# A patch-embedding buffer ordered by pairs of patches, copied by ScalarE alone in twelve pieces per group

### Which function is being tuned?

```python
# x: (64, 3, 224, 224) float32; 8 x 8 patches of 28 x 28 pixels; hidden size 128
patches = X.reshape(B, C, 8, 28, 8, 28)
patches = patches.transpose(0, 2, 4, 1, 3, 5).reshape(B, 64, C * 28 * 28)
tokens = jnp.einsum('bpi,hi->bph', patches, W) + b
tokens = jnp.concatenate([cls, tokens], axis=1) * pos_embed
...
h = h + slice_attention(layernorm(h))
h = h + routed_ffn(layernorm(h))      # attention, top-1 of 8 experts
```

### Which lines change?

Another order of the dense buffer, and other copies into it.

`xd` changes from [step, patch] to [pair of patches, step, patch of the pair]. A matmul's 256 columns are then 128 runs of two neighbouring elements, 42 elements apart. Before, one group took eight copies on DVE (two or three steps of 256 patches each) and three on ACT (28 partitions x 7 steps x 256 patches), group 0 having all of its copies on ACT. After, all are on ACT: for each channel's block of 7 steps four pieces, two of 96 partitions and two of 28, each for half the patches, 64 pairs x 2 x 7 = 896 elements a partition. The innermost run of a piece reads 7 neighbouring pixels and writes every second element. The last six pieces of a group are made in slots 0 to 4 of the group's own body, the first six in slots 4 to 7 of the body before. One semaphore counts all pieces.

```diff
-    T_AT = [4, 6]
+    PIECES = 4
+    X_AT = {0: ((0, 1, 2), (0, 1, 3)), 1: ((0, 2, 0),), 2: ((0, 2, 1),), 3: ((0, 2, 2),), 4: ((0, 2, 3), (1, 0, 0)),
+            5: ((1, 0, 1),), 6: ((1, 0, 2), (1, 0, 3)), 7: ((1, 1, 0), (1, 1, 1))}
...
-        xd = sb("xd", [T128, STEPS, GI * NPP])
+        xd = sb("xd", [T128, GI * NPP // 2, STEPS, 2])
...
         def load_pixels(eng, g, p, zeroed=None):
             if g >= 2:
-                eng.wait_ge(s_xm0, 8)
-                upto(eng, s_xm, 8, g - 3)
-                upto(eng, s_xq, C, g - 2)
+                upto(eng, s_xq, C * PIECES, g - 2)
...
         # TensorE, patch_products
-                    if s == s0:
-                        if g == 0:
-                            pe.wait_ge(s_xm0, slot + 1)
-                        upto(pe, s_xm, 8, g - 1, slot + 1)
                     if s == s0 or s % TAIL == 0:
-                        upto(pe, s_xq, C, g, s // TAIL + 1)
-                    mm = nc.tensor.matmul(ps_t[:, 0:GI * NPP], w_tok[0:KP, s, :], xd[0:KP, s, :],
+                        upto(pe, s_xq, C * PIECES, g, (s // TAIL + 1) * PIECES)
+                    mm = nc.tensor.matmul(ps_t[:, 0:GI * NPP], w_tok[0:KP, s, :], xd[0:KP, :, s, :],
                                           start=(s == 0), stop=(s == STEPS - 1))
...
         # ScalarE
-            def pixel_tail(g, c):
-                if c == 0:
+            def pixel_columns(g, c, k):
+                if c == 0 and k == 0:
                     act.wait_ge(s_x[g % 2], (g // 2 + 1) * 16 * C * GI)
-                upto(act, s_pt, 8, g - 1, T_DONE[c])
-                px = xbuf[g % 2].rearrange("p (a n) -> p n a", n=PS)
-                copy(xd[96:96 + PS, c * TAIL:(c + 1) * TAIL, :], px[32 * c:32 * c + PS, STEPS:PS, :], s_xq)
+                if k == 0:
+                    upto(act, s_pt, 8, g - 1, T_DONE[c])
+                px = xbuf[g % 2].rearrange("p (a r n) -> p a r n", r=2, n=PS)
+                dense = xd[:, :, :, :].rearrange("p a s r -> p a r s")
+                n = GI * NPP // 4
+                a0, s0 = k % 2 * n, c * TAIL
+                if k < 2:
+                    copy(dense[0:96, a0:a0 + n, :, s0:s0 + TAIL], px[0:96, a0:a0 + n, :, s0:s0 + TAIL], s_xq)
+                else:
+                    copy(dense[96:96 + PS, a0:a0 + n, :, s0:s0 + TAIL],
+                         px[32 * c:32 * c + PS, a0:a0 + n, :, STEPS:PS], s_xq)
...
-                    if slot == 0 and T:
-                        pixel_tail(i, 2)
-                    if slot in T_AT and on(i, -1):
-                        pixel_tail(i + 1, T_AT.index(slot))
+                    for ahead, c, k in X_AT[slot]:
+                        if on(i, -ahead):
+                            pixel_columns(i + ahead, c, k)
...
         # VectorE
-                    if slot == 0 and T and i > 0:
-                        pixel_columns(i, 7)
-                    if slot > 0 and on(i, -1):
-                        pixel_columns(i + 1, slot - 1)
...
-                v.tensor_copy(xd[0:96, s0:s0 + n, :], px[0:96, s0:s0 + n, :]).then_inc(s_xm, 1)
```

More of the change, by code:

```diff
@@ L203, in vit_tower_kernel @@
         s_gapz = sem("blocks_zeroed")
-        s_xm = sem("pixel_columns_dense")
-        s_xm0 = sem("first_pixel_columns_dense")
-        s_xq = sem("pixel_tail_dense")
+        s_xq = sem("pixel_columns_dense")
         s_pt = sem("patch_products_by_slot")
@@ L735, in _ @@
             bodies(sp, body)
-            upto(sp, s_xm, 8, G - 2)
-            upto(sp, s_xq, C, G - 1)
+            upto(sp, s_xq, C * PIECES, G - 1)
             sp.dma_start(w1_sb[:, :, 0:HID], w1.rearrange("e c n -> c e n")).then_inc(s_moew, 16)
@@ L1178, in _ @@
             act.preload_act_table(ACT.Exp)
-            def pixel_columns(g, k):
-                s0, n = sum(T_SLOT[:k]), T_SLOT[k]
-                px = xbuf[g % 2].rearrange("p (a n) -> p n a", n=PS)
-                copy(xd[0:96, s0:s0 + n, :], px[0:96, s0:s0 + n, :], s_xm0)
-            def pixel_tail(g, c):
-                if c == 0:
-                    act.wait_ge(s_x[g % 2], (g // 2 + 1) * 16 * C * GI)
-                upto(act, s_pt, 8, g - 1, T_DONE[c])
-                px = xbuf[g % 2].rearrange("p (a n) -> p n a", n=PS)
-                copy(xd[96:96 + PS, c * TAIL:(c + 1) * TAIL, :], px[32 * c:32 * c + PS, STEPS:PS, :], s_xq)
+            def pixel_columns(g, c, k):
+                if c == 0 and k == 0:
+                    act.wait_ge(s_x[g % 2], (g // 2 + 1) * 16 * C * GI)
+                if k == 0:
[9 more added lines that the diff above has]
+                         px[32 * c:32 * c + PS, a0:a0 + n, :, STEPS:PS], s_xq)
             def copy(dst, src, s):
                 nc.scalar.activation(dst, src, ACT.Copy).then_inc(s, 1)
[L1196 to L1201, removed]
+            for k in range(PIECES):
+                pixel_columns(0, 0, k)
+            for k in range(2):
+                pixel_columns(0, 1, k)
             def body(i, j, p):
```

### Where does the old version spend its time?

One profiled execution on the slowest core, in us unless ns is written; L12 is line 12 of the kernel. 1 busy time (PEld: TensorE's weight loads), 2 busy tenths in 40 slices (PEclk: granted clock), 3 DMA queues, 4 the chain that ended last, 5 costly groups with the idle time before them and its releaser, 6 DMA issues.

```text
span 1085.6 us, 19938 instructions
## 1 busy us (share of the span) xinstructions
PE 926.6 (85%) x6474; PEld 800.8 (74%) x6475; DVE 730.7 (67%) x2358; ACT 568.1 (52%) x1019; POOL 394.1 (36%) x495
## 2 busy tenths in 40 slices
PE   2678988999898989899999989898999888659881
PEld 1567877878787878778787878787797777558771
DVE  7286585685969696878787787859655565446662
ACT  1856466464746565655646464644424232148770
POOL 6010011222324242332424242524323344539995
PEclk9788869888988989898989898989858665569996
DMA  7784422404040312313040400000000050024334
GB/s 174 188 176 90 90 56 44 90 6 90 6 90 21 80 45 56 70 40 84 19 90 11 90 11 1 12 1 12 9 3 11 1 186 6 8 55 54 52 47 98
DMA packets 75761, 61.65 MB, mean 57 GB/s; under 512 B 8120, under 2 KB 72348, under 8 KB 75484
## 3 DMA queue, kind: packets, MB, share of 16 engines
q1 hardware_dynamic: 64684, 54.58, 21.5%
q0 software_dynamic: 7808, 4.83, 3.4%
q10 hardware_dynamic: 3184, 1.14, 0.6%
HBM read 51.45 MB, written 11.75 MB: 58 GB/s over the span
## 4 chain that ended last, share of the span: by engine, by line
PE 47%; DVE 22%; issue 12%; POOL 8%; SPq 5%; DMA 2%; ACT 2%; POOLq 0%; DVEq 0%; ACTq 0%
PE ps_t L902 7%; PE ps_a L946 5%; DVE xd L1582 4%; PE ps_s L913 4%; PE ps_e L933 4%; PE ps_a L963 4%; POOL rs_m L532 3%; PE ps_a L1060 3%; PE ps_a L977 3%; PE ps_a L1042 2%; PE ps_e L922 2%; DVE bd L1533 2%; SPq L474 2%; PE ps_a L1016 2%; PE ps_f L970 2%
## 5 line engine op out<-in xcount | busy, mean ns | idle before, releaser
L902 PE MATMUL ps_t<-xd,w_tok 124*128 124x256 f32 x672 | 210.2, 436 | 16.3 <-ACT xd L1194 16.3
L1194 ACT ACTIVATE xd<-arena 28x1792 f32<-28x1792 f32 (+2 forms) x56 | 178.2, 3193 | 13.1 <-DMA arena<-in_x 12.3
L1582 DVE COPY xd<-arena 96x512 f32<-96x512 f32 (+1 forms) x120 | 143.3, 1200 | 28.6 <-DMA arena<-in_x 25.1
L902 PEld LDWEIGHTS ps_t<-xd,w_tok 124*128 124x128 f32 x672 | 133.8, 216 | 37.2 <-issue 11.2
L1194 ACT ACTIVATE eT<-ps_e 65x260 f32<-65x260 f32 x128 | 49.1, 383 | 212.5 <-PE ps_e L922 211.0
L1539 DVE RECIPROCAL rcx<-ps_e 65x4 f32<-65x4 f32 x128 | 22.4, 175 | 155.1 <-PE ps_e L933 154.3
L810 POOL TENSOR_TENSOR km<-kT,head_mask 128x260 f32<-128x260 f32 x128 | 81.3, 641 | 124.8 <-PE ps_s L913 124.7
L913 PE MATMUL ps_s<-km,qT 128*65 128x260 f32 x256 | 97.7, 469 | 12.5 <-DVE e L1432 10.3
L922 PEld LDWEIGHTS ps_e<-ident,e 65*65 65x65 f32 x512 | 60.3, 173 | 60.0 <-issue 52.9
L933 PE MATMUL ps_e<-va,eT 65*65 65x17 f32 x1024 | 94.5, 228 | 10.1 <-ACT eT L1194 9.9
L933 PEld LDWEIGHTS ps_e<-va,eT 65*65 65x65 f32 x1024 | 87.5, 165 | 18.4 <-ACT eT L1194 14.6
(11 more groups left out here) (244 smaller groups left out, 2003.2 us busy)
## 6 DMA issues: line engine op xcount, KB each, us to landing
arena<-in_x SPq DMA_DIRECT2D x192, 196.0 KB
osb<-rows_by_expert SPq DMA_DIRECT2D x40, 66.0 KB, 1.9
h_rows<-h SPq DMA_DIRECT2D x16, 130.0 KB
out<-h_rows SPq DMA_DIRECT2D x1, 2080.0 KB, 8.8
arena<-in_L_ffn_W SPq DMA_DIRECT2D x1, 2048.0 KB, 9.7
arena<-in_L_tok_W SPq DMA_DIRECT2D x1, 1176.0 KB, 6.0
h_rows<-hT_all SPq DMA_DIRECT2D x2, 512.0 KB
rows_by_expert<-ts,pos_i POOLq DMA_INDIRECT x64, 2.2
```

Source lines behind the costliest of these rows:

```text
L902: mm = nc.tensor.matmul(ps_t[:, 0:GI * NPP], w_tok[0:KP, s, :], xd[0:KP, s, :], start=(s == 0), stop=(s == STEPS - 1))
L1194: nc.scalar.activation(dst, src, ACT.Copy).then_inc(s, 1)
L1582: v.tensor_copy(xd[0:96, s0:s0 + n, :], px[0:96, s0:s0 + n, :]).then_inc(s_xm, 1)
```

### What were the times without the change?

| what | before |
|---|---|
| time, median of 3 runs | 1091.77 us |
| profiled execution, its own time | 1087.78 us |
| its span | 1085.6 us |
| TensorE (PE) busy | 926.6 us (85%) |
| VectorE (DVE) busy | 730.7 us (67%) |
| ScalarE (ACT) busy | 568.1 us (52%) |
| chain that ended last: PE, DVE, issue, ACT | 47%, 22%, 12%, 2% |
| granted TensorE clock, mean | 0.831 |
| `xd` copies on DVE | 120, 143.3 us busy |
| `xd` copies on ACT | 56, 178.2 us busy |

### What did the forecast say?

It took VectorE's nearly full late stretch, with its pixel copies on the chain of waits, to leave TensorE idle. Gains of 33, 11 and about 8 us, 52 less a few for new waits, gave 1043 us, between 1008 and 1080.

### Faster or slower?

Faster: a run takes 5.6% less time than it did.

The kernel after takes 1029.82 us (median of four, 1028.9 to 1030.39) against 1090.74 us for the kernel before: a ratio of 0.944, interval 0.941 to 0.947, or 60.9 us less.

The account below looks back on a forecast made before the run.

Parts of the forecast that it names:

- The main cause: Late in each body VectorE is nearly full, TensorE has gaps; moving eight copies takes 9.6 us a group off VectorE.
- the rival as a cause: ScalarE's three blocks of 3.49 us, in front of the exponentials, set the time of the kernel before; no chance given.
- The two terms for the full bodies: Over eleven full bodies: 33 us from TensorE's idle time and 11 us from a higher granted clock.
- TensorE's gaps: TensorE idle 3.65 us a full body, of which 3 counted as gain over eleven bodies, 33 us.
- a higher clock: After a fuller stretch, up to 5 us a body could come back; about 1 counted, 11 us.
- a "few" for new waits: Unsized deduction of a few us from the summed gain of 52 us, for waits the change adds.
- ScalarE stays near 30 us a body: ScalarE loses three copies, 10.5 us, and gains twelve pieces estimated at 0.95 us each, 11.4 us a body.
- The slower end that the prediction named: Pieces keep 1.95 ns an element, ScalarE reaching 40 us a body, or TensorE's pair reads slow: about 1110 us; slower 0.11.
- TensorE reads pairs more slowly: Matmul reads of pairs 42 elements apart are slower than 256 neighbours; a way to the slower end, 1 to 2 us a body.
- the four early bodies and the start ... give about 8: Before the eleven full bodies, including the start where group 0 had all copies on ScalarE: about 8 us gained.

### Why was the prediction right, and which of its terms were mis-sized?

The prediction put the time at 1043 us, faster by 48; measured were 1029.8 and 60.9. A body, below, is one period of the pipeline, in which one group of 4 images gets its patch products; it has eight slots.

The main cause is the one it gave: VectorE's pixel copies stood in the last part of each body, where VectorE was nearly full (4.87 of 5 us) and TensorE waited for it, 1.39, 0.44 and 1.08 us in one body. Cutting those copies alone to 8 of their 256 patches brought the kernel before from 1090 to 1042 us. Giving the changed kernel four idle copies of 1.55 us for each body took 36.2 us back when they stood in the last four slots, where the same waits returned (1.24, 0.45 and 1.09 us), and 2.9 us when they stood in the first four. ScalarE's blocks of 3.49 us, the rival as a cause, were worth nothing measurable alone (1087 us with them cut to 8 patches).

The two terms for the full bodies were mis-sized, and it is luck that their sum fits. The prediction counted 33 us over eleven bodies for TensorE's gaps and 11 us for a higher clock, 44 us together. From the tokens of group 4 to those of group 15, eleven bodies, 41.9 us were gained, but TensorE's idle time gave only 18.5 us of it (37.4 to 18.9), and 23.4 us were busy time of the same matmuls, at a mean clock of 0.94 in place of 0.89. The waits for VectorE did go, from 2.91 us in one body to 0.34. But a wait for a ScalarE copy behind the new pieces rose from 0.35 to 1.41 us, about 12 us over eleven bodies by this estimate, where the prediction had set aside a "few" for new waits. The clock gave the difference back: it stood at its lower level for 6.8 us of a body instead of 10.2. That the clock would rise was forecast, but by too little, and it does not follow the sum of the waits: with VectorE's copies alone cut, TensorE was idle for longer than before, 44.9 us, as it then waited up to 2.79 us for ScalarE, and yet was busy for 34.8 us less, at a clock of 0.95. What in the waits sets the time at the lower clock stays open. One full body shows the same: 4 us were forecast, 3 from gaps and 1 from the clock, and 3.4 us came, gaps falling by 3.67 - 1.75 = 1.9 us and busy time by 47.54 - 46.02 = 1.5 us.

"ScalarE stays near 30 us a body": held, at 31.75 us, though the piece was mis-sized: estimated 0.95 us, measured 1.12, so twelve are 13.4 us and not 11.4. The slower end that the prediction named, in which pieces keep the rate of 1.95 ns an element, is real, but belongs to the other order of the buffer: with the same pieces writing their steps 256 elements apart a piece took 1.75 us and the kernel 1072 us, still faster than before, where the prediction had about 1110. The order by pairs is therefore worth 43 us of the change's 61. The Trainium skill says on the page "SBUF — State Buffer" (section "Specifications (TRN2)") that SBUF is reached in lines of 16 bytes and that full bandwidth needs at least two hits in each line. ScalarE's three rates agree: 1.95 ns an element with reads 112 bytes apart, 1.95 with writes 1 KB apart, 1.25 with reads of seven neighbours and writes 8 bytes apart. TensorE's reads of pairs, two hits in a line, are not quite at full speed here, 403 ns for a matmul against 379 with neighbours, and the measurement decides.

"TensorE reads pairs more slowly" was thus true, though the prediction had named it only on the slower side. At 24 ns for each of 42 matmuls it is 1.0 us a body at most; two bodies at the same clock of 0.96, one with pairs and one with neighbours, differ by 0.7 us of TensorE's busy time.

The gaps that stayed are no longer waits behind VectorE's copies: the chain of waits runs there through GpSimd's scatter, the layer norm, and two ScalarE pieces (2.09 us) ahead of the copy `eT`, the one for which TensorE waits 1.41 us.

The early part was too small as well: "the four early bodies and the start ... give about 8". The tokens of group 0 came 14.6 us sooner; after group 3 only 8.5 us were left, but the next body gave 7.4 more. By group 4 it was 15.9 us, double the term. With VectorE's copies alone cut, group 4's tokens came 15.0 us sooner, so this part is mostly VectorE as well, though group 0's came only 3.9 us sooner there. Together 15.9 + 41.9 = 57.8 us, and the part behind the last group did not move.

### What carries over to other kernels?

Ask where in the period an engine's work stands before asking how much of it there is: 6.2 us of VectorE copies a body cost 36 us in all in the last four slots and 3 in the first four. Before moving a strided copy to another engine, look at both sides of its access: reading runs of seven neighbours and writing 8 bytes apart made an element a third faster, and that, more than the free time on ScalarE, made the move pay. Read a gap of TensorE together with the clock behind it: here the busy time that came back (23.4 us) was more than the idle time (18.5 us). When the first limit goes, look for what stood hidden behind it: blocks on ScalarE worth nothing measurable before were worth at least 14 us after.

### What did the runs show of the hardware that was not expected?

With nearly no pixel copies left on either engine, bodies of the same 360 matmuls, in one execution of 1028 us, took either 43.9 or 51.8 us, and the clock tells them apart:

```profile
449.94:501.77 51.83, 51.17 (x360) 45.08 (x360) 33.34 (x120) 20.24 (x48) 17.70 (x22) 0.80 0.24 53
501.77:545.66 43.89, 42.09 (x360) 36.48 (x360) 33.55 (x121) 20.19 (x48) 17.66 (x22) 1.00 0.28 62
```

Ahead of the first, TensorE had these gaps, and then ran at the lower level (a mean of 0.68 over the two microseconds in which it fell):

```profile
446.00:448.00 2.00, 1.81 (x9) 1.19 (x7) 1.89 (x6) 0.53 (x2) 1.70 (x2) 1.00 0.38 105
448.00:449.94 1.94, 1.47 (x19) 1.50 (x20) 1.83 (x8) 0.38 (x1) 1.61 (x3) 1.00 0.13 34
449.94:452.00 2.06, 2.06 (x18) 2.06 (x18) 1.25 (x6) 0.91 (x2) 1.58 (x3) 0.68 0.06 13
```

Ahead of the second it had gaps of the same size, and stayed at 2.4 GHz:

```profile
498.00:500.00 2.00, 1.65 (x8) 1.11 (x6) 1.89 (x6) 0.36 (x2) 1.60 (x2) 1.00 0.34 92
500.00:502.00 2.00, 1.70 (x21) 1.73 (x22) 1.93 (x7) 0.50 (x2) 1.76 (x2) 1.00 0.16 41
502.00:504.00 2.00, 2.00 (x22) 1.84 (x22) 1.50 (x8) 1.27 (x3) 1.36 (x3) 1.00 0.01 1
```

Idle time was 0.19 + 0.47 = 0.66 us in the one and 0.35 + 0.30 = 0.65 us in the other; the body that fell to the lower clock took 7.9 us longer. Which gap of this size brings the clock down was not settled.

VectorE's copies of before went at two rates with the same stride of 112 bytes: 620 ns for 96 x 512 elements (1.2 ns each) and 1551 ns for 96 x 768 (2.0 each). The line for the smaller shape, from 500 to 703 us (count, then busy us and mean ns of one):

```profile
L1582 DVE COPY xd<-arena 96x512 f32<-96x512 f32 x12 | 7.4, 620 | 0.0
```

The idle copies of 96 x 768 that were given to the changed kernel, which read at 32 bytes' distance, took 1550 ns. Why two steps at a time went faster than three was not tried.
